# Sequence 1 of an MLP by tables of steps, with two sets of weight sum tiles and ring loads first in each pair

### Which function is being tuned?

```python
cond = silu(c) @ wc.T + bc
sh1, sc1, g1, sh2, sc2, g2 = split(cond, 6)
h = ln(x) * (1 + sc1) + sh1
x = x + g1 * gqa_attn(h, wq, wk, wv, wo)     # 16 heads, 4 of keys and values
h = ln(x) * (1 + sc2) + sh2
x = x + g2 * (gelu(h @ w1.T + b1) @ w2.T + b2)   # w1: 2048 x 512
```

### Which lines change?

- Sequence 1: what each engine does behind each tile j stands in tables, in which the steps lie at other tiles than before. S is a weight sum, X statistics, M moments, P the reciprocal root, F the shift, N the norm, H the taking apart (now by ScalarE), T the transposes, J the join, D the modulation, m the high part of a mixed block, R a ring load, O0 the output of sequence 0.
- The tiles of the weight sums are there twice, and the first sum is made at the end of sequence 0. The stores of high and low parts count on semaphores of their own; ScalarE's next high part waits for the last one's store, GpSimd's next sum but one for the low part's.
- In a pair the sync engine issues ring loads ahead of the output store, the x loads and the gate and residual loads, which are spread over the first three rounds. VectorE takes `acc` of the sequence before in the first round of the pair, behind C22. The steps for the next pair's sequences lie a round later.
- The order of the mixed blocks is changed (block 1 first), and what each product waits for.

```diff
-MIXED = tuple((q, i) for q in (*CHAIN, 1, 4, 6) for i in range(2))
+MIXED = tuple((q, i) for q in (1, *CHAIN, 4, 6) for i in range(2))
-SUMS_AT = (2, 4, 5, 7, 9, 11, 12, 14)
+SECOND_SP = "S0 O0 S1 X3 S2 T2 S3 T3 S4 S5 S6 S7 R0 R1 R2 R3 R4 R5 R6 R7"
+SECOND_POOL = "S1 P2 S2 S3 S4 P3 S5 S6 S7 B1"
+SECOND_ACT = ("S0", "", "S1", "N2 S2", "H201", "H223 S3", "N3", "S4 H301 D201", "H323 D223", "S5", "D301 S6", "D323 S7", "m0 m1",
+              "m2 m3", "m4 m5", "m6 m7")
+SECOND_DVE = ("S0", "X2", "M2 S1 F2", "", "S2 X3 M3", "", "F3 J201 S3", "J223", "S4", "C3 J301 S5",
+              "J323", "S6", "S7", "", "", "")
+MIX_AT = {12: (0, 4), 13: (4, 8), 14: (8, 12), 15: (12, 16)}
+MIX_HIGHS, MIX_EARLY = 8, 16
...
+        s_more = sb(st, "s_more", [P, N], f32r)
+        s_tiles = [[t[:, :] for t in spare[1]], [gated[1][:, :].bitcast(f32r), s_more[:, :]]]
...
             def pair(c, has_next):    # sync engine
                 for jp in range(JP):
-                    if jp == 0:
-                        store(2 * c - 1)
-                        load_out_parts(2 * c)
-                        if has_next:
-                            sp.wait_ge(mix_split, c * len(MIXED))
-                            load_x(2 * c + 2)
-                            load_x(2 * c + 3)
                     for q in range(NQ):
                         if first + jp * NQ + q <= last:
                             load_product(first + jp * NQ + q)
-                        if q == 3 and has_next and jp in (3, 5):
-                            turn_halves(2 * c + (2 if jp == 3 else 3))
+                        if jp == 0 and q == 3:
+                            store(2 * c - 1)
+                        if jp < 2 and q == 5 and has_next:
+                            sp.wait_ge(mix_split, c * len(MIXED))
+                            load_x(2 * c + 2 + jp)
+                        if jp == 2 and q == 5:
+                            load_out_parts(2 * c)
+                        if q == 3 and has_next and jp in (4, 6):
+                            turn_halves(2 * c + (2 if jp == 4 else 3))
...
             def mix_weights(jp):      # GpSimd
-                if jp > 0:
-                    pool.wait_ge(s_stored, 64 * jp)
+                if jp > 1:
+                    pool.wait_ge(lo_stored[jp % 2], 32 * (jp // 2))
...
+            def halve_next(s, tt):    # ScalarE
+                if tt == 0:
+                    act.wait_ge(out_stored, 16)
+                    act.wait_ge(turned, (s - 1) * 128)
+                act.wait_ge(normed, (s - 1) * TT + (tt + 1))
+                for i in range(2):
+                    nc.scalar.activation(parts[:, tt, i, :], x_words(s, tt)[:, i, :], ACT.Copy).then_inc(halved, 1)
             def sums_high(jp):
+                if jp > 0:
+                    act.wait_ge(hi_stored, 32 * jp)
+                    act.wait_ge(s_lo, 2 * jp)
...
                     combine(c, jp, "C22")   # VectorE, in a pair
+                    if jp == 0:
+                        take_acc(2 * c - 1)
...
                 if jp == 0 and q == 0:      # TensorE
-                    pe.wait_ge(mix_split, mix_no(c, 1, 1))
+                    pe.wait_ge(mix_split, mix_no(c, 0, 1))
...
+                if jp == 0 and q == 2:
+                    pe.wait_ge(mix_split, mix_no(c, 3, 1))
```

More of the change, by code:

```diff
@@ L126 @@
 RING_SLOTS = ((2, 0), (2, 1), (13, 0), (13, 1), (14, 0), (14, 1), (15, 0), (15, 1))
-MIX_SLOTS = (8, 9, 10, 11, 12, 3, 4, 5, 6, 7)
+MIX_SLOTS = (3, 4, 8, 9, 10, 11, 12, 5, 6, 7)
 CHAIN = (2, 0, 5, 3)
-MIXED = tuple((q, i) for q in (*CHAIN, 1, 4, 6) for i in range(2))
[L130 to L134, removed]
-COMBINED = ("U2", "U3", "C22", "C21", "C12")
-SUMS_AT = (2, 4, 5, 7, 9, 11, 12, 14)
+MIXED = tuple((q, i) for q in (1, *CHAIN, 4, 6) for i in range(2))
+MIX_STEPS = (("low", 1, 0), ("low", 1, 1), ("mix", 2, 0), ("mix", 2, 1), ("low", 2, 0), ("mix", 0, 0), ("low", 2, 1),
+             ("mix", 0, 1), ("low", 0, 0), ("mix", 5, 0), ("low", 0, 1), ("mix", 5, 1), ("low", 5, 0), ("mix", 3, 0),
+             ("low", 5, 1), ("mix", 3, 1), ("low", 3, 0), ("low", 3, 1), ("low", 4, 0), ("low", 4, 1), ("low", 6, 0),
+             ("low", 6, 1))
+COMBINED = ("U2", "U3", "C22", "C21", "C12")
+SECOND_SP = "S0 O0 S1 X3 S2 T2 S3 T3 S4 S5 S6 S7 R0 R1 R2 R3 R4 R5 R6 R7"
[6 more added lines that the diff above has]
+MIX_HIGHS, MIX_EARLY = 8, 16
 DOWNS = 2 * NJ - 2
-MIX_HIGH_AT = {3: (0, 1), 4: (2,), 5: (3,), 6: (4,), 7: (5,), 8: (6,), 9: (7, 8), 10: (9, 10), 11: (11, 12), 12: (13,)}
+B_ROUNDS = (NJ - 4) // 4
+MIX_HIGH_AT = {2: (0, 1), 4: (2, 3), 5: (4,), 6: (5,), 7: (6,), 8: (7,), 9: (8,), 10: (9, 10), 11: (11, 12), 12: (13,)}
 RESID_AFTER = {0: (0,), 1: (1,), 2: (2, 3)}
@@ L1455, in mlp @@
         a_tile = [as_f32(t[:, :]) for t in spare[0]]
-        s_tile, s_high = spare[1], spare[2]
+        s_more = sb(st, "s_more", [P, N], f32r)
+        s_tiles = [[t[:, :] for t in spare[1]], [gated[1][:, :].bitcast(f32r), s_more[:, :]]]
+        s_high = spare[2]
         up = [ps(st, f"up{i}", [P, N]) for i in range(2)]
@@ L1468, in mlp @@
         w1_in, w2_in = [as_f32(s[0][:, :]) for s in spare], [as_f32(s[1][:, :]) for s in spare]
-        x_loaded, stats_done, moments_done, eps_added = sem("x_loaded2"), sem("stats_done2"), sem("moments_done2"), sem("eps_added2")
+        x_loaded, xs_loaded, stats_done, moments_done, eps_added = sem("x_loaded2"), sem("xs_loaded"), sem("stats_done2"), sem("moments_done2"), sem("eps_added2")
         rstd_ready, shift_ready, normed, cond_copied = sem("rstd_ready2"), sem("shift_ready2"), sem("normed2"), sem("cond_copied2")
@@ L1477, in mlp @@
         b2_loaded, gate_loaded, resid_loaded, out_stored = sem("b2_loaded"), sem("gate_loaded2"), sem("resid_loaded2"), sem("out_stored")
-        blocks_stored, a_ready, s_ready, s_hi, s_lo, s_stored = (sem(n) for n in (
-            "blocks_stored", "a_ready", "s_ready", "s_hi", "s_lo", "s_stored"))
+        blocks_stored, a_ready, s_ready, s_hi, s_lo, hi_stored = (sem(n) for n in (
+            "blocks_stored", "a_ready", "s_ready", "s_hi", "s_lo", "hi_stored"))
+        lo_stored = [sem(f"lo_stored{i}") for i in range(2)]
         mix_ready, mix_hi, mix_split = sem("mix_ready"), sem("mix_hi"), sem("mix_split")
         ring_loaded = [sem(f"ring_loaded{r}") for r in range(len(ring))]
-        b_stored, b_loaded = [sem(f"b_stored{n}") for n in range(4)], [sem(f"b_loaded{n}") for n in range(4)]
+        b_moved = [sem(f"b_moved{n}") for n in range(4)]
         product_done, p1_copied, combined = sem("product_done"), sem("p1_copied"), sem("combined")
@@ L1520, in tile_of, with stored_no, loaded_no @@
             return NJ - 4 + m if m < 4 else m - 4
-        def b_count(c, n):
-            return ((c - 1) * (NJ - 4) // 4 + n // 4 + 1) * 16
+        def stored_no(c, n):
+            return ((c - 1) * 2 * B_ROUNDS + n // 4 + 1) * 16
+        def loaded_no(c, n):
+            return ((c - 1) * 2 * B_ROUNDS + B_ROUNDS + n // 4 + 1) * 16
         def mix_no(c, q, i):
@@ L1619, in load_x @@
                     for a in range(2):
-                        sp.dma_start(xs[:, a, 0:2, :], halves[a]).then_inc(x_loaded, 16)
+                        sp.dma_start(xs[:, a, 0:2, :], halves[a]).then_inc(xs_loaded, 16)
             def load_out_parts(b):
@@ L1647, in store_sums @@
             def store_sums(jp):
[L1649 to L1656, removed]
+                for n, stored, tiles in ((s_hi, hi_stored, s_high), (s_lo, lo_stored[jp % 2], s_tiles[jp % 2])):
+                    for tile, at in ((0, S2), (1, S3)):
+                        sp.wait_ge(n, 2 * jp + tile + 1)
+                        sp.dma_start(w1s_dram[jp, at:at + 2, :, 0 if tiles is s_high else 1, :].rearrange("d p f -> p d f"),
+                                     as_f32(tiles[tile][:, :]).rearrange("p (d f) -> p d f", d=2)).then_inc(stored, 16)
             def load_product(g):
@@ L1668, in load_product @@
                 if g < JP * NQ:
-                    sp.wait_ge(s_stored, (jp + 1) * 64)
+                    sp.wait_ge(hi_stored, (jp + 1) * 32)
+                    sp.wait_ge(lo_stored[jp % 2], (jp // 2 + 1) * 32)
                 sp.dma_start(as_f32(ring[r][:, :, :, :]).rearrange("p a i f -> p (a i f)"),
@@ L1674, in store_b @@
                 sp.wait_ge(b_gelu, b_tile_no(c, n))
-                sp.dma_start(hid_dram[n, :, :], b_tile[n % 4]).then_inc(b_stored[n % 4], 16)
+                sp.dma_start(hid_dram[n, :, :], b_tile[n % 4]).then_inc(b_moved[n % 4], 16)
             def load_b(c, n):
                 sp.wait_ge(pair_split, pair_no(c, NJ + n))
-                sp.wait_ge(b_stored[n % 4], b_count(c, n))
-                sp.dma_start(b_tile[n % 4], hid_dram[n, :, :]).then_inc(b_loaded[n % 4], 16)
+                sp.wait_ge(b_moved[n % 4], max(stored_no(c, NJ - 8 + n % 4), loaded_no(c, n) - 16))
+                sp.dma_start(b_tile[n % 4], hid_dram[n, :, :]).then_inc(b_moved[n % 4], 16)
             def plain():
@@ L1701, in second @@
```

(127 more changed lines are left out.)

### Where does the old version spend its time?

How to read it: one execution, slowest core, us unless ns; L and a number is a source line. 1 busy time by engine, 2 the same in 40 slices (tenths; PEclk the granted TensorE clock), 3 DMA queues, 4 the chain that set the end, 5 groups by cost and what they waited for, 6 DMA issues and landing times.

```text
span 1457.3 us, 19168 instructions
## 1 busy us (share of the span) xinstructions
PE 1391.8 (96%) x6733; PEld 1000.0 (69%) x6733; DVE 879.9 (60%) x1471; ACT 740.6 (51%) x1333; POOL 640.8 (44%) x279
## 2 busy tenths in 40 slices
PE   6999999999999999999999988889997999999998
PEld 4655666656656665655588867668886888878886
DVE  3777777776877777677633566625473354833343
ACT  6377657575666758566734435424342344423231
POOL 3067587677868687678410375410033000330012
PEclk9999999999999999999999999989999999999999
DMA  7332322323232322423364564566544665445523
GB/s 277 90 87 54 112 56 82 104 84 114 80 105 55 93 91 82 116 85 102 110 210 149 138 189 116 176 221 198 171 157 152 189 185 163 152 160 167 158 75 120
DMA packets 149294, 190.44 MB, mean 131 GB/s; under 512 B 45816, under 2 KB 70408, under 8 KB 149200
## 3 DMA queue, kind: packets, MB, share of 16 engines
q1 hardware_dynamic: 149200, 189.23, 43.1%
HBM read 108.91 MB, written 40.93 MB: 103 GB/s over the span
## 4 chain that ended last, share of the span: by engine, by line
PE 74%; DVE 6%; POOL 5%; DMA 5%; issue 4%; SPq 4%; ACT 2%; DVEq 0%; POOLq 0%; ACTq 0%
PE acc L2317 15%; PE proj_bank L1173 12%; PE turn L2304 8%; PE key_bank L1257 7%; PE pv_bank L1266 7%; PE row_bank L1244 7%; PE up L2304 6%; PE up L1585 3%; PE acc L2270 3%; POOL probs_sum L682 3%; DMA ring<-w1s_scratch 2%; PE sum_bank L1276 2%; DVE neg_max L987 2%; SPq L1633 1%; SPq L552 1%
## 5 line engine op out<-in xcount | busy, mean ns | idle before, releaser
L987 DVE TENSOR_REDUCE neg_max<-row_bank 128x1 f32<-128x512 f32 x512 | 337.4, 683 | 140.7 <-PE row_bank L1244 136.4
L811 ACT ACTIVATE probs<-key_bank 128x512 f32<-128x512 f32 x512 | 299.5, 597 | 160.8 <-PE key_bank L1257 158.8
L682 POOL TENSOR_TENSOR probs_sum<-probs_sum,probs 128x2048 f32<-128x2048 f32 x62 | 285.5, 4605 | 14.3 <-ACT probs L811 7.5
L2317 PE MATMUL acc<-w_t,hidden 128*128 128x512 f32 x1152 | 271.9, 392 | 0.6 <-DVE hidden L2153 0.6
L2317 PEld LDWEIGHTS acc<-w_t,hidden 128*128 128x128 f32 x1152 | 217.5, 189 | 48.2 <-DVE hidden L2153 2.9
L1257 PE MATMUL key_bank<-q_stack,k_stack 128*128 128x512 f32 x512 | 217.5, 428 | 3.4 <-ACT probs L811 2.8
L1244 PE MATMUL row_bank<-k_stack,q_stack 96*128 96x512 f32 x512 | 203.3, 408 | 3.7 <-DVE neg_max L987 2.2
L1774 POOL TENSOR_TENSOR y<-y,resid 128x512 f32<-128x512 f32 x30 | 40.5, 1382 | 321.6 <-DVE y L2074 321.6
L682 POOL TENSOR_TENSOR probs_sum<-probs 128x2048 f32<-128x2048 f32 x31 | 142.5, 4597 | 82.6 <-ACT probs L811 82.6
L1257 PEld LDWEIGHTS key_bank<-q_stack,k_stack 128*128 128x128 f32 x512 | 96.1, 188 | 83.7 <-issue 46.9
L1266 PE MATMUL pv_bank<-probs,v 128*32 128x512 f32 x1024 | 123.1, 598 | 0.0
(11 more groups left out here) (204 smaller groups left out, 1844.0 us busy)
## 6 DMA issues: line engine op xcount, KB each, us to landing
ring<-w1s_scratch SPq DMA_DIRECT2D x168, 256.0 KB, 3.4
q_stack<-spare SPq DMA_DIRECT2D x384, 64.0 KB, 2.0
hid_scratch<-spare SPq DMA_DIRECT2D x36, 256.0 KB, 3.8
spare<-hid_scratch SPq DMA_DIRECT2D x36, 256.0 KB, 2.6
xa<-in_x_dram SPq DMA_DIRECT2D x8, 1024.0 KB, 9.4
resid<-in_x_dram SPq DMA_DIRECT2D x8, 1024.0 KB, 7.2
x_scratch<-resid SPq DMA_DIRECT2D x8, 1024.0 KB, 4.5
spare<-in_L_cond_w_dram SPq DMA_DIRECT2D x32, 256.0 KB, 3.6
```

What stands on the lines that cost most here:

```text
L682: nc.gpsimd.tensor_tensor(probs_sum[:, :, :], first_in[:, :, :], probs[kt][:, :, :], ALU.add).then_inc(added, 1)
L811: nc.scalar.activation(probs[kt][:, r, :], key_bank[r % 2][:, :], ACT.Exp).then_inc(exp_done, 1)
L987: nc.vector.tensor_reduce(out=neg_max[:, g % 2, i:i + 1], in_=row_bank[(g + i) % 2][:, :], op=ALU.max, axis=AX.X, negate=True).then_inc(ro ...
L2317: last = nc.tensor.matmul(acc[tt][:, :], hidden[n % 2][i][:, tt * P:tt * P + P], w_t[:, j, 2 + k, :], start=(own == 0 and m == 0), stop=(o ...
```

### How long did it take before?

| | us |
|---|---|
| time, median of 3 (lowest to highest) | 1459.79 (1458.47 to 1462.68) |
| profiled execution | 1459.29 |
| its span in the trace | 1457.3 |
| busy: PE / DVE / ACT / POOL | 1391.8 / 879.9 / 740.6 / 640.8 |
| PE share of the chain that ended last | 74% |

### What was predicted before the run?

TensorE was taken to bound the second part, the MLP. Gains of 27 us in the pairs and 7.5 us in sequence 1, together 34.5 of 1459.8 us, gave 1425 us, range 1415 to 1436.

### Faster or slower?

The edit saved 3.0% of the run time.

The changed kernel takes 1416.08 us (median of four runs, 1415.25 to 1417.0) where the kernel before, on the same chip, takes 1460.15 us (1458.47 to 1462.68). The ratio is 0.9697, 95% interval 0.968 to 0.9714: 44.1 us less. The profiled execution took 1415.25 us, its span is 1413.2 us.

The account below looks back on a forecast made before the run.

Parts of the forecast that it names:

- what bounds the MLP: In the kernel's second part TensorE sets the time, losing only two kinds of waits: at pair starts and in sequence 1.
- what the pairs would give: Start of the three pairs: 22.9 us of waits plus 4.8 us of cold starts, less 1 us left over: 27 us.
- the 22.9 us: TensorE's three waits for weight blocks, one at each pair's start; nearly all expected back.
- the slow restarts: Cold starts of TensorE after two of the three pair-start waits, 2.4 us each, 4.8 us expected back.
- order and spreading: In the pairs: ring loads issued first, bulk spread over three rounds; nearly all of 22.9 us back, not divided between them.
- The step that failed: Sequence 1: about half of 13.2 + 1.8 us expected to stay, so a gain of 7.5 us.
- the 13.2 us of waiting: TensorE's five waits in sequence 1 of the kernel before, the longest 9.93 us; about half expected to stay.
- the 1.8 us slow restart: Sequence 1, after the longest wait: 12 matmuls take 4.65 us instead of 2.88; about half expected to stay.
- The waits that the prediction pointed at: Sequence 1: joins wait for all eight transposes, ScalarE's next high part for the last one's store; about half the loss stays.
- taking the output tiles inside the first round of a pair: First round of a pair: costs under 1 us, since TensorE needs those banks only in the second.
- The way to a slower time: Sync engine held at output store starves the ring, new store waits double sequence 1's stalls: 1475 us; slower given 0.03.
- the wait of 9.93 us: TensorE's longest in sequence 1, before 877.80; VectorE's hidden tile stood behind a join that took 7.18 us.

### Why was the prediction right, and where it was not?

The prediction was 1425 us, between 1415 and 1436; 1416.08 us was measured, inside the range at its low end. By the traces the change gave 44.1 us where 34.5 were forecast: 1.3 us more in the pairs, 5.6 more in sequence 1, and 2.7 ahead of both. These 2.7 us lie in a stretch where most of the difference is older than anything the change touches; as far as they move the number, that is luck.

Right was what bounds the MLP and what the pairs would give. It said that TensorE waits at the start of each pair because about 4 MB of stores and loads are issued ahead of the weight blocks, that issuing the blocks first and spreading the rest gives nearly all of the 22.9 us back, and with them the slow restarts, 27 us in sum. The pairs became 28.3 us shorter, and the wait for the ring is gone from the trace. The restarts were counted at 2.4 us twice; from start to start, at the 2.72 us that 12 matmuls take elsewhere, they come to 2.6 and 2.1 us, nearly the same sum. This is the main cause of the gain: with the pairs alone put back, the kernel took 1446.5 us instead of 1416.08 (32.2 us more in the pairs of its trace), with 25.0 us of waiting for the ring.

The prediction named order and spreading together and did not divide the gain. With all transfers kept in the first round, but behind four ring loads, the kernel took 1434.64 us. The block behind the 4 MB came about 16 us after the first of them was issued in both orders; what differed was how much work TensorE still had in hand, 4.6 us before and 9.8 us in this experiment. Order, with the other steps that moved in the pairs, gave 14.0 us and spreading 18.2, counted from the kernel with the pairs alone put back. The Trainium skill says, in "DMA: Bandwidth & Descriptors", section "Queues, rings and completion order", that on each DMA engine the descriptors are consumed in ring order. The trace of the kernel before fits that: behind the 4 MB a block of 256 KB took 10.9 us from issue to use (943.47 to 954.38, with TensorE waiting for it), while the median of all such loads was 3.4 us to landing.

The step that failed is the size of the gain in sequence 1. The prediction said that about half of the 13.2 us of waiting and of the 1.8 us slow restart would stay, because joins still wait for all transposes and the high parts now wait for stores behind them: 7.5 us of gain. Sequence 1 became 13.1 us shorter, and 2.3 us of waiting are left. The waits that the prediction pointed at are there: ScalarE stands 5.58 us before a high part, waiting for a store, and VectorE 3.62 and 2.96 us before joins. But they lie behind a hidden tile that is already done, and the next one is due a tile later. TensorE takes 5.44 us for a tile, up and down product, and the gelu, high and low part of one take about 2 us (0.66, 0.60 and 0.69), so waits of 3.62 and 2.96 us fit in between. The one of 5.58 us was just too long: the gelu behind it started late, and TensorE waited 0.47 us.

```profile
883.52 0.63 ACT L1891 ACTIVATE spare<-gated 128x512 fp32r<-128x512 f32 x1 [5.58 <-DMA w1s_scratch<-spare]
...
884.58 0.64 ACT L1873 ACTIVATE up<-up,bias_cols 128x512 f32<-128x512 f32 x1
...
885.89 0.69 DVE L2087 TENSOR_TENSOR hidden<-up,hidden 128x512 fp32r<-128x512 f32 x1 [0.33 <-ACT hidden L1882]
...
886.63 3.03 PE L2281 MATMUL acc<-w_t,hidden 128*128 128x512 f32 x12 [0.47 <-DVE hidden L2087]
```

The prediction counted waits of engines off the path as if TensorE saw them. The other 1.79 us that are left, at 905.43, come from neither joins nor stores: VectorE is busy with the mixed blocks ahead of that hidden tile.

```profile
900.09 3.48 DVE L2134 TENSOR_TENSOR mixed<-xa,mixed 128x512 fp32r<-128x512 f32 x2
...
903.49 1.29 DVE L2120 TENSOR_TENSOR turn<-xs 128x512 f32<-128x512 f32 x2
...
904.70 0.68 DVE L2087 TENSOR_TENSOR hidden<-up,hidden 128x512 fp32r<-128x512 f32 x1
```

How near the edge this is, the experiments show. With half of each join one tile earlier the kernel took 1424.9 us: a join that waited 6.88 us stood ahead of a hidden tile, and TensorE waited 5.92 us for that one. With one set of sum tiles it took 1432.8 us, since the sums then wait for a store, up to 14.3 us, and ScalarE's gelu stands behind the split of such a sum. With the half-words taken apart on VectorE again it took 1419.31 us. Undone one at a time these cost sequence 1 6.6, 15.6 and 5.0 us; together that is more than the 13.1 us gained, so they are not parts of a sum. What the new order of the mixed blocks and the other moved steps give by themselves was not tried.

That taking the output tiles inside the first round of a pair costs under 1 us holds: no wait for those banks appears. The way to a slower time, that the sync engine held at the output store starves the ring, did not come: the store is issued at 928.57 us, 12.1 us after the pair's first product, and TensorE is busy without a gap from 928 to 945.

### What carries over to other kernels?

Where one queue carries both small blocks that the bound engine is about to use and large transfers that have time, count the lead: blocks already on chip times the work on each, against the time of all bytes queued ahead of the next block. Lengthen the one by order and shorten the other by spreading; here the first, with the steps that moved along with it, was worth 14.0 us and the second 18.2. For engines that work in order, put a step that waits for a long transfer behind the piece that the bound engine needs next, and give it at least one period of that engine; then judge a wait by who stands behind it, not by its length.

### What did the runs show of the hardware?

VectorE's 16-bit copies depend on GpSimd. In the kernel that takes the half-words apart on VectorE again, four copies took 4.71 us while GpSimd was at work. Four others took 1.41 us: GpSimd had been waiting 9.06 us, to 872.78, and here its sum, started while the copies ran, was the one that took longer, 1.54 us, where a sum of that line in the changed kernel took 0.74 (at 869.74). The four copies on ScalarE in the changed kernel took 2.18 us with GpSimd at work. First group: the kernel with the half-words on VectorE; second: the changed kernel.

```profile
852.17 4.71 DVE L2076 COPY y<-xa 128x512 uint16<-128x512 uint16 x4
...
872.31 1.41 DVE L2076 COPY y<-xs 128x512 uint16<-128x512 uint16 x4
...
872.78 1.54 POOL L1801 TENSOR_TENSOR gated<-spare 128x256 f32<-128x256 f32 x1 [9.06 <-DMA w1s_scratch<-s_more]
```

```profile
849.56 2.18 ACT L1863 ACTIVATE y<-xa 128x512 uint16<-128x512 uint16 x4
```

So the move to ScalarE takes a step that alone would be slower (0.62 us a copy instead of 0.42) to where it doesn't contend. The Trainium skill, "SBUF — State Buffer", section "SBUF: two separate sides", states that VectorE and GpSimd share one port pair, which one of them holds for a whole instruction (VectorE when it works in a two-port mode or reads two tiles in SBUF), and that ScalarE never waits for it. The trace fits that: each of the 16 copies on ScalarE in sequence 1 of the changed kernel took 0.61 to 0.62 us, whether GpSimd was at work or not.

The kernel before shows the same around its longest wait. The join ahead of it, from 870.00 us on, took 7.18 us for its eight copies, with GpSimd at work nearly all the time; the join of the other sequence took 2.83 us for eight, within a stretch of 5.64 us in which GpSimd waited. How much of the wait of 9.93 us this makes was not tried by a run. Both groups are of the kernel before: GpSimd beside the first join, and the second join with the GpSimd sum behind it.

```profile
870.22 2.85 POOL L1781 TENSOR_TENSOR spare<-w_t 128x512 f32<-128x512 f32 x2
```

```profile
898.91 2.83 DVE L2061 COPY xs<-crossed 128x512 uint16<-128x512 uint16 x8 [3.52 <-DMA crossed<-y]
...
902.18 0.74 POOL L1790 TENSOR_TENSOR spare<-spare 128x256 f32<-128x256 f32 x1 [5.64 <-DMA w1s_scratch<-spare]
```

The clock after a short wait was not the same each time. TensorE waited for the same tile of sequence 1 for 1.76 to 1.79 us in four kernels. In the changed kernel the 12 matmuls behind it took 3.06 us, at a granted clock of 1.00, which is 2.4 GHz. With all bulk transfers in a pair's first round they took 4.62 us, with the half-words on VectorE 4.48 us, and with the pairs alone put back 4.61 us: there the mean clock was 0.63, 0.65 and 0.63, so part of that stretch ran at the lower level, 1.2 GHz. The lines of the changed kernel and of the one with all bulk in the first round:

```profile
905.43 3.06 PE L2281 MATMUL acc<-w_t,hidden 128*128 128x512 f32 x12 [1.79 <-DVE hidden L2087]
```

```profile
906.68 4.62 PE L2281 MATMUL acc<-w_t,hidden 128*128 128x512 f32 x12 [1.76 <-DVE hidden L2087]
```

In all four the clock was 1.00 in the 5 to 6 us ahead. A longer wait did not always bring it down either: with one set of sum tiles one of 3.29 us (at 914.46) left the clock at 1.00 and the 12 matmuls at 3.06 us. Why it fell in some and not in others was not tried; a wait of nearly the same length cost another 1.5 us or nothing.
